# Attention context product: values as a float32 stationary side in four column groups

## The chip, the cores and the metric

The kernel runs on one core of one Trainium2 chip. The metric is the device time of one execution in microseconds; the median of several runs is compared.

## What is computed

Sixteen samples x of 256 tokens by 256 features go through four layers: a conditioned block with one of three routes, a second conditioned block, one transformer layer with 16 heads, and a rotation of pairs. The change is in the transformer layer's attention. Cut to that, the reference is:

```python
x = _ln(src) * (1.0 + scale) + shift
q = (x @ Wq + bq).reshape(B, S, N_HEAD, HEAD_DIM).transpose(0, 2, 1, 3)     # HEAD_DIM = 16
k = (x @ Wk + bk)...;  v = (x @ Wv + bv)...
scores = jnp.einsum('bhqd,bhkd->bhqk', q / math.sqrt(HEAD_DIM), k) + attention_bias
scores = jnp.where(src_mask, -jnp.inf, scores)
probs = jax.nn.softmax(scores, axis=-1)
ctx = jnp.einsum('bhqk,bhkd->bhqd', probs, v).transpose(0, 2, 1, 3).reshape(B, S, D)
x = x + (ctx @ Wo + bo)
```

All inputs and the result are float32.

## The kernel before

The program has four stages, one after the other: `conditioning`, `first_layers`, `attention` and `feed_forward`. The stage `attention` treats the 16 samples one after another, in two lanes of buffers. A sample has 16 units; a unit is a pair of heads by one of two chunks of 128 queries. Four units make a group (four heads, both chunks: `GH` = 4, `GU` = 4).

Each engine runs a fixed list, written out by `run_slots`: one slot for every unit k, and in it the steps of several units at different depths. TensorE does `scores(k+5)`, `turn(k+2)` (four transposes of 128x128 that put keys on the partitions) and `apply(k)`, the context product; VectorE does `add_bias(k+4)` (bias, and the lowest value) and `turned_low(k+1)`; ScalarE does `turned_high(k+1)` and `exps(k+3)`; GpSimd adds the masks to the bias and spreads the keys by head (`k_head`). In certain slots of a sample stand the steps of the next sample (`turn_x`, `queries`, `keys`, `values` and the copies after them, in slots 0 to 12) and the last steps of the one before (`turn_ctx` in slot 2 and `output` in slot 5 of TensorE). Semaphores bind the engines. SP's queue loads biases, masks, weights of the feed-forward, and a copy of the next sample into `b_x_rows` (`copy_x`).

The context product before works in parts of 16 bits. The values of a sample are split into three bfloat16 parts (`v_part`, written by two copies of ScalarE and two subtractions of GpSimd) that lie beside each other with a column of ones: 49 columns a head. The transposed probabilities are split into two float16 parts: `turned_high` (ScalarE, L1114) copies them out of PSUM, `turned_low` (VectorE, L1204) subtracts that copy. For each of two heads, two chunks of keys and two parts, `apply` multiplies once:

```python
last = pe.matmul(ps[:, V_BANK + g, col:col + VW], pT[:, x % NP_, h, (2 * j + kc) * P:(2 * j + kc + 1) * P],
                 v_part[l][:, kc, head, :], start=(kc + h == 0), stop=(kc + h == 2))
```

The probabilities are the stationary side (128x128) and the values the moving one (49 columns), eight products a unit (L1039); queries come out on the partitions. Once a group, `sum_group` adds the three parts (L1212), takes the reciprocal of the ones' column (L1214), and `norm_group` multiplies (two instructions, L1221) into `ctx_rows`. `turn_ctx` (L987) transposes these rows for the output projection.

Plain float32 products (both sides F32, not F32R) stand in the first layers: `to_features` (L515) and `to_rows` (L524) with 256 moving columns; for W_in there are 2 x 2 products for each of the 16 samples. L351, in `conditioning`, is a plain float32 product with 16 stationary and 512 moving columns, two in all. The projections of the attention use F32R in two parts and three products each (`matmul3`, L379 to L381).

Of the kernel before, what the change touches and what calls it, by code (L numbers as in the profile page):

```python
# [23 lines left out]
P = 128  # L24
# [776 lines left out]
def attention(nc, a, t, ps):  # L801
# [13 lines left out]
    VW = 3 * HD + 1  # L815
# [4 lines left out]
    with ExitStack() as ctx:  # L820
# [3 lines left out]
        def sem(name):  # L824
            return ctx.enter_context(nc.semaphore(name))

        x_rows = sb("b_x_rows", [P, TC, D])
# [5 lines left out]
        v_full = sb("b_v_full", [P, TC, D])  # L833
        v_rest = sb("b_v_rest", [P, TC, D])
        v_part = [sb(f"b_v{l}", [P, TC, NH, VW], BF16) for l in range(LANES)]
# [10 lines left out]
        pT = sb("b_pT", [P, NP_, 2, 2 * S], F16)  # L846
        sums = sb("b_sums", [P, 2, TC * GH, HD])
        recip = sb("b_recip", [P, 2, TC * GH])
# [7 lines left out]
            "x_mm", "q_mm", "k_mm", "v_mm", "c_mm", "o_mm", "x_hi", "q_hi", "k_hi", "v_hi", "v_mid", "c_hi",  # L856
            "x_lo", "q_lo", "k_lo", "v_full", "v_rest", "v_lo", "c_lo", "x4", "mask", "x3b")}

        score_mm, scored, exped = sem("b_score_mm"), sem("b_scored"), sem("b_exped")
        turned, t_hi, t_lo, applied = sem("b_turned"), sem("b_t_hi"), sem("b_t_lo"), sem("b_applied")  # L860

        group_read, normed = sem("b_group_read"), sem("b_normed")
# [3 lines left out]
        x_in = sem("b_x_in")  # L866
# [28 lines left out]
        def _(sp):  # L895
# [7 lines left out]
            def copy_x(b):  # L903
                sp.dma_start(x_rows[:, :, :].rearrange("p (o c) d -> p o c d", o=1),
                             t["x3"][:, bass.ds(b, 1), :, :]).then_inc(x_in, 16)

            copy_x(1)
# [7 lines left out]
            def loads(b, more=True):  # L915
                if more:

                    wait_apart(sp, q["x_mm"], b + 1)
                    copy_x(b + 1)
# [14 lines left out]
            loads(B - 1, more=False)  # L934

        @block.tensor
        def _(pe):
# [16 lines left out]
            def turn_x(i, x):  # L954
                if isinstance(i, int) and LANES * i + x == 0:
                    src = t["x3"][:, 0, :, :]
                else:
                    src = x_rows[:, :, :]

                    pe.wait_ge(x_in, 16 * (LANES * i + x // UNITS))  # L960
                    pe.wait_ge(q["v_full"], seq(i, x - UNITS))
# [20 lines left out]
            def turn_ctx(i, x):  # L982
                pe.wait_ge(normed, GROUPS * seq(i, x))
                pe.wait_ge(q["x4"], seq(i, x))
# [40 lines left out]
            def apply(i, x):  # L1025
                u, l = x % UNITS, x // UNITS % LANES
                pair, c = heads(u)
                g = (x // GU) % 2
                if u == 0:
                    pe.wait_ge(q["v_lo"], seq(i, x))  # L1030
                if u % GU == 0:
                    pe.wait_ge(group_read, 2 * (TURN // GU) * i + 2 * (x // GU + 1))
                pe.wait_ge(t_lo, at(i, x) + 2)
                for j in range(2):
                    head = 2 * pair + j
                    col = (c * GH + head % GH) * VW
                    for kc in range(TC):
                        for h in range(2):
                            last = pe.matmul(ps[:, V_BANK + g, col:col + VW], pT[:, x % NP_, h, (2 * j + kc) * P:(2 * j + kc + 1) * P],  # L1039
                                             v_part[l][:, kc, head, :], start=(kc + h == 0), stop=(kc + h == 2))  # L1040
                last.then_inc(applied, 1)

            def slot(k, i, here):
# [536 lines left out]
```

## Time and profile before

| | |
|---|---|
| median of 3 runs | 991.29 us (990.58 to 991.44) |
| profiled execution | 991.4 us, span 989.7 us |
| mean granted clock of TensorE | 0.958 |
| busy: TensorE, VectorE, ScalarE, GpSimd | 891.7, 781.4, 654.6, 652.6 us |

The profile is of one execution on the chip, taken by the hardware profiler. The span goes from its first to its last instruction, the execution's own time has some 1.7 us around that. PE is a matmul on TensorE, PEld a load of its stationary side, DVE VectorE, ACT ScalarE, POOL GpSimd. PEclk is the granted clock as a share of 2.4 GHz. The end of a matmul is modelled and matmuls overlap, so their starts say more than their durations.

### The profile page before, as it was taken

What the parts mean: (1) busy time and instruction counts of PE and PEld (TensorE: products, weight loads), DVE (VectorE), ACT (ScalarE), POOL (GpSimd) and SP (SyncE); (2) the same over time, 40 slices, a digit from 0 to 9 for tenths busy, and PEclk for the clock granted to TensorE, in tenths of its full rate; (3) what the DMA queues carried; (4) which work ended last, traced back from release to release, by engine and by line L of the source; (5) the groups of instructions that cost most, each with busy time, mean ns of one, the idle gap of its engine ahead of it and who ended that gap; (6) DMA issues with size and microseconds to landing.
All of it is one profiled execution on the core that took longest, in us unless ns stands there. A gap on an engine that the chain in (4) does not pass through costs nothing. (4 is left out here: it accounts for less than half of the span.)

```text
span 989.7 us, 22584 instructions
## 1 busy us (share of the span) xinstructions
PE 891.7 (90%) x7349; PEld 793.4 (80%) x7350; DVE 781.4 (79%) x2472; ACT 654.6 (66%) x1346; POOL 652.6 (66%) x702
## 2 busy tenths in 40 slices
PE   4679887888479999999999999999999599999996
PEld 2557676667368888888888888888888499999996
DVE  4368989997549999999999999999999645555552
ACT  2045546555158778888788887888878456666662
POOL 1144656665488878978789787897877136666653
PEclk9589989989789999999999999999999799999999
DMA  8500111000074554545545454464541000000000
GB/s 281 178 22 23 46 41 42 22 23 23 18 240 138 155 168 142 173 128 157 161 142 179 126 165 150 143 189 124 161 134 44 1 11 22 21 21 21 21 22 33
DMA packets 92169, 96.76 MB, mean 98 GB/s; under 512 B 7772, under 2 KB 85508, under 8 KB 91940
## 3 DMA queue, kind: packets, MB, share of 16 engines
q1 hardware_dynamic: 90020, 91.30, 29.4%
q10 hardware_dynamic: 1728, 3.15, 1.0%
q8 instruction: 54, 0.88, 0.4%
q0 software_dynamic: 320, 1.05, 0.3%
q14 instruction: 47, 0.39, 0.1%
HBM read 87.32 MB, written 4.23 MB: 93 GB/s over the span
## 5 line engine op out<-in xcount | busy, mean ns | idle before, releaser
L1108 ACT ACTIVATE b_prob<-b_prob,b_lowest 128x256 f32<-128x256 f32 x512 | 230.9, 502 | 4.4 <-DVE b_lowest L1198 4.4
L1198 DVE CUSTOM_DVE_ANT_0 b_prob<-ps,b_bias 128x256 f32<-128x256 f32 x512 | 194.3, 416 | 21.8 <-PE ps L1015 21.0
L1114 ACT ACTIVATE b_pT<-ps 128x512 f16<-128x512 f32 x256 | 152.0, 594 | 72.2 <-PE ps L1021 67.9
L1287 POOL TENSOR_TENSOR b_bias<-b_bias,b_mask_sum 128x1024 f32<-128x1024 f32 x64 | 152.9, 2390 | 69.1 <-DVE b_k L1168 69.1
L1303 POOL TENSOR_SCALAR b_k_head<-b_k,b_head_rows 128x512 fp32r<-128x512 f32 x256 | 176.1, 705 | 0.0
L1204 DVE TENSOR_TENSOR b_pT<-ps,b_pT 128x512 f16<-128x512 f32 x256 | 172.4, 673 | 1.2 <-ACT b_pT L1114 1.0
L1021 PEld LDWEIGHTS ps<-ident,b_prob 128*128 128x128 f32 x1024 | 125.6, 140 | 38.4 <-ACT b_prob L1108 5.9
L1021 PE MATMUL ps<-ident,b_prob 128*128 128x128 f32 x1024 | 153.6, 272 | 1.4 <-DVE b_pT L1204 1.2
L1013 PE MATMUL ps<-b_k_head,b_q 128*128 128x512 f32 x256 | 135.4, 529 | 2.4 <-DVE b_lowest L1198 1.2
L1015 PE MATMUL ps<-b_k_head,b_q 128*128 128x512 f32 x256 | 101.6, 397 | 0.0
L1014 PE MATMUL ps<-b_k_head,b_q 128*128 128x512 f32 x256 | 101.0, 395 | 0.0
L1039 PE MATMUL ps<-b_v,b_pT 128*128 128x49 bf16 x2048 | 93.1, 184 | 0.8 <-DVE b_pT L1204 0.7
L1039 PEld LDWEIGHTS ps<-b_v,b_pT 128*128 128x128 f16 x2048 | 89.0, 96 | 3.9 <-DVE b_pT L1204 1.1
L379 PE MATMUL ps<-c_h_part,w_ff 128*128 128x256 f32 x256 | 74.2, 290 | 0.8 <-DVE c_h_part L1456 0.8
L380 PE MATMUL ps<-c_h_part,w_ff 128*128 128x256 f32 x256 | 73.5, 287 | 0.0
L381 PE MATMUL ps<-c_h_part,w_ff 128*128 128x256 f32 x256 | 73.4, 287 | 0.0
L379 PE MATMUL ps<-w_ff,c_act_part 128*128 128x256 f32 x256 | 73.0, 285 | 0.0
L381 PE MATMUL ps<-w_ff,c_act_part 128*128 128x256 f32 x256 | 72.5, 283 | 0.0
L380 PE MATMUL ps<-w_ff,c_act_part 128*128 128x256 f32 x256 | 72.4, 283 | 0.0
L1466 DVE TENSOR_TENSOR c_act_part<-c_act,c_act_part 128x512 fp32r<-128x512 f32 x64 | 47.3, 740 | 30.9 <-ACT c_act_part L1427 30.3
L1410 ACT ACTIVATE c_h<-ps,vecs 128x256 f32<-128x256 f32 x32 | 16.4, 561 | 67.1 <-PE ps L1379 67.1
L578 ACT ACTIVATE a_f<-a_v,shift,scale 128x256 f32<-128x256 f32 x64 | 35.1, 596 | 38.7 <-DVE a_v L701 38.5
(210 smaller groups left out, 2399.9 us busy)
## 6 DMA issues: line engine op xcount, KB each, us to landing
b_bias<-in_fside_Bx16xSxS SPq DMA_DIRECT2D x64, 1024.0 KB, 5.6
x_lane<-in_x SPq DMA_DIRECT2D x16, 256.0 KB, 2.7
out<-c_rot SPq DMA_DIRECT2D x16, 256.0 KB, 2.1
b_x_rows<-x SPq DMA_DIRECT2D x15, 256.0 KB, 2.5
a_ada<-ada_scratch ACTq DMA_DIRECT2D x12, 256.0 KB, 3.0
b_ff_raw<-in_ff SPq DMA_DIRECT2D x8, 256.0 KB, 5.9
rows<-in_rows SPq DMA_DIRECT2D x1, 1152.0 KB, 12.2
p_w<-in_L_cond_W SPq DMA_DIRECT2D x1, 1024.0 KB, 9.4
```

Source lines behind the costliest of these rows:

```text
L379: pe.matmul(out, lhs[0], rhs[0], start=first, stop=False)
L380: pe.matmul(out, lhs[0], rhs[1], start=False, stop=False)
L381: return pe.matmul(out, lhs[1], rhs[0], start=False, stop=last)
L1013: pe.matmul(out_, qh, kh, start=(c != 0), stop=False)
L1021: last = pe.transpose(ps[:, T_BANK + x % 2, j * P:(j + 1) * P], prob[:, x % NP_, j * P:(j + 1) * P], t["ident"][:, :])
L1039: last = pe.matmul(ps[:, V_BANK + g, col:col + VW], pT[:, x % NP_, h, (2 * j + kc) * P:(2 * j + kc + 1) * P], v_part[l][:, kc, head, :], s ...
L1108: act.activation(prob[:, r, j * S:(j + 1) * S], prob[:, r, j * S:(j + 1) * S], ACT.Exp, bias=lowest[:, r, j:j + 1], scale=-1.0).then_inc(e ...
L1114: act.activation(pT[:, x % NP_, 0, :], ps[:, T_BANK + x % 2, :], ACT.Copy).then_inc(t_hi, 1)
L1198: dve.tensor_tensor_reduce(prob[:, r, j * S:(j + 1) * S], ps[:, S_BANK + x % 2, j * S:(j + 1) * S], bias[:, u // GU, 2 * (pair % 2) + j, c ...
L1204: dve.tensor_tensor(pT[:, x % NP_, 1, :], ps[:, T_BANK + x % 2, :], pT[:, x % NP_, 0, :], ALU.subtract).then_inc(t_lo, 1)
L1287: pool.tensor_tensor(bias[:, g, :, 1, :], bias[:, g, :, 1, :], mask_sum[l][:, :].rearrange("p (o s) -> p o s", o=1).to_broadcast([P, GH, S ...
L1303: last = pool.tensor_scalar(k_head[:, pair % KM, :, j, :], k_part[l][:, pair // 4, :, :], head_rows[:, head:head + 1], 0.0, ALU.mult, ALU.add)
```

## The change

The values stay float32 (`v_tile`), with a column of ones and zeros up to 32 columns a head, written by VectorE alone. They become the stationary side: the four heads of a group stand in four column groups of 32, and each gives 32 partitions of the result. The transposed probabilities stay float32 too and are the moving side, both chunks of queries at once (256 columns). `apply` runs once a group, with 8 plain float32 products in place of 32 of 16 bits. The result has features on the partitions; ScalarE copies half a sample (two groups) out of PSUM (`half_copy`), TensorE turns it back with four transposes (`turn_back`), and VectorE takes the reciprocal and multiplies (`half_sums`, `half_norm`). The splits of values and probabilities, the sums over parts and `copy_x` are gone; `turn_x` reads the sample where it lies. `turn_ctx`, `output` and the steps bound to them stand one or two slots later. The core of the diff:

```diff
+    VT = 32
+    HALVES = 2
-        v_part = [sb(f"b_v{l}", [P, TC, NH, VW], BF16) for l in range(LANES)]
+        v_tile = [sb(f"b_v{l}", [P, TC, NH, VT]) for l in range(LANES)]
-        pT = sb("b_pT", [P, NP_, 2, 2 * S], F16)
+        NPT = 4
+        pT = sb("b_pT", [P, NPT, 2 * TC, TC, P])
+        ctxT = sb("b_ctxT", [P, 2 * S])
...
-            copy_x(1)
...
             def turn_x(i, x):
+                src = t["x3"][:, x // UNITS, :, :]
+                if x >= UNITS:
+                    pe.wait_ge(q["v_in"], seq(i, x - UNITS))
...
             def turn(i, x):
                 pe.wait_ge(exped, 2 * at(i, x))
-                pe.wait_ge(t_lo, at(i, x))
+                if x >= 2:
+                    pe.wait_ge(copied, at(i, x) - 2)
...
             def apply(i, x):
+                g, l = x // GU, x // UNITS % LANES
+                half = g // 2
+                pe.wait_ge(q["v_in"], seq(i, x))
+                if half >= HALVES:
+                    pe.wait_ge(half_out, half - HALVES + 1)
+                pe.wait_ge(copied, at(i, x))
+                at_ = g % 2 * S
+                for kc in range(TC):
+                    for h in range(GH):
+                        pair = (g * GH + h) // 2
+                        last = pe.matmul(ps[h * VT:(h + 1) * VT, V_BANK + half % 2, at_:at_ + S],
+                                         v_tile[l][:, kc, g % GROUPS * GH + h, :],
+                                         pT[:, pair % NPT, h % 2 * TC + kc, :, :].rearrange("p c q -> p (c q)"),
+                                         start=(kc == 0), stop=(kc == TC - 1))
                 last.then_inc(applied, 1)
+
+            def turn_back(half):
+
+                pe.wait_ge(half_out, half + 1)
+                if half % HALVES == 0 and half:
+                    pe.wait_ge(q["x4"], half // HALVES)
+                if half % HALVES == 1:
+                    pe.wait_ge(normed, half)
+                for c in range(TC):
+                    for g in range(2):
+                        at_ = (c * 2 + g) * P
+                        last = pe.transpose(ps[:, X_BANK, at_:at_ + P], ctxT[:, g * S + c * P:g * S + (c + 1) * P],
+                                            t["ident"][:, :])
+                last.then_inc(half_back, 1)
...
-                    for when, what in ((2, turn_ctx), (5, output)):
+                    for when, what in ((4, turn_ctx), (6, output)):
...
+                if s % 8 == 2 and k - 4 in here:
+                    turn_back((k - 4) // (UNITS // HALVES))
...
-                if k in here:
+                if k in here and k % GU == GU - 1:
                     apply(i, k)
...
             def turned_high(i, x):
+                pair, c = x // TC, x % TC
                 act.wait_ge(turned, at(i, x) + NP_)
-                act.wait_ge(applied, at(i, x))
-                act.activation(pT[:, x % NP_, 0, :], ps[:, T_BANK + x % 2, :], ACT.Copy).then_inc(t_hi, 1)
+                if pair >= NPT:
+                    act.wait_ge(applied, (pair - NPT) // 2 + 1)
+                act.activation(pT[:, pair % NPT, :, c, :], ps[:, T_BANK + x % 2, :].rearrange("p (j q) -> p j q", q=P),
+                               ACT.Copy).then_inc(copied, 1)
+
+            def half_copy(half):
+
+                act.wait_ge(applied, 2 * half + 2)
+                if half:
+                    act.wait_ge(half_back, half)
+                act.activation(ctxT[:, :], ps[:, V_BANK + half % 2, :], ACT.Copy).then_inc(half_out, 1)
...
-                    for when, what in ((0, x_high), (3, q_high), (6, k_high), (11, v_high), (12, v_middle)):
+                    for when, what in ((0, x_high), (3, q_high), (6, k_high)):
...
+                if s % 8 == 1 and k - 3 in here:
+                    half_copy((k - 3) // (UNITS // HALVES))
...
             def v_whole(i, x):
...
+                dve.tensor_tensor(v_rows[:, :, :, 0:HD],
+                                  ps[:, bank_of(i, x, V_BANK), :].rearrange("p (c h d) -> p c h d", c=TC, d=HD),
...
-            def turned_low(i, x):
-                dve.wait_ge(t_hi, at(i, x))
-                dve.tensor_tensor(pT[:, x % NP_, 1, :], ps[:, T_BANK + x % 2, :], pT[:, x % NP_, 0, :],
-                                  ALU.subtract).then_inc(t_lo, 1)
...
+            def half_sums(half):
+
+                back = ps[:, X_BANK, :].rearrange("p (c h f) -> p c h f", c=TC, f=VT)
+                dve.wait_ge(half_back, half + 1)
+                dve.reciprocal(recip[:, half % HALVES, :, :], back[:, :, :, HD]).then_inc(half_recip, 1)
+
+            def half_norm(half):
+                l, at_ = half // HALVES % LANES, half % HALVES * (D // HALVES)
+                back = ps[:, X_BANK, :].rearrange("p (c h f) -> p c h f", c=TC, f=VT)
+                dve.wait_ge(half_recip, half + 1)
+                dve.tensor_tensor(ctx_rows[l][:, :, at_:at_ + D // HALVES].rearrange("p c (h d) -> p c h d", d=HD),
+                                  back[:, :, :, 0:HD],
+                                  recip[:, half % HALVES, :, :].rearrange("p c (h o) -> p c h o", o=1)
+                                  .to_broadcast([P, TC, NH // HALVES, HD]), ALU.mult).then_inc(normed, 1)
...
+                if s % 8 == 2 and k - 4 in here:
+                    half_sums((k - 4) // (UNITS // HALVES))
...
-                    for when, what in ((3, ctx_low), (6, residual)):
+                    for when, what in ((5, ctx_low), (7, residual)):
...
+                if s % 8 == 3 and k - 5 in here:
+                    half_norm((k - 5) // (UNITS // HALVES))
...
-                pool.memset(v_part[l][:, :, :, 3 * HD:VW], 1.0).then_inc(once, 1)
+                pool.memset(v_tile[l][:, :, :, HD + 1:VT], 0.0).then_inc(once, 1)
+                pool.memset(v_tile[l][:, :, :, HD:HD + 1], 1.0).then_inc(once, 1)
...
-                        if pair == 2:
-                            pool.wait_ge(q["v_hi"], n)
-                            pool.tensor_tensor(by_head(v_rest), by_head(v_full), v_part[l][:, :, :, 0:HD],
-                                               ALU.subtract).then_inc(q["v_rest"], 1)
```

## Rows read from the trace of the kernel before

**Rows 1.** The page, part 1: busy us (share of the span) and instructions.
```profile
PE 891.7 (90%) x7349; PEld 793.4 (80%) x7350; DVE 781.4 (79%) x2472; ACT 654.6 (66%) x1346; POOL 652.6 (66%) x702
```

**Rows 2.** Busy time by stretch (us: PE, PEld, DVE, ACT, POOL, PEclk, DMA).
```profile
140.00:160.00 20.00, 18.13 (x94) 15.49 (x92) 15.44 (x49) 11.72 (x21) 12.10 (x14) 1.00 0.14 39
288.00:773.00 485.00, 481.02 (x4782) 422.99 (x4781) 468.59 (x1636) 403.98 (x884) 397.55 (x404) 1.00 0.47 145
```

**Rows 3.** Line L1204 (`turned_low`): duration ns min/median/max, first and last start.
```profile
L1204 DVE TENSOR_TENSOR b_pT<-ps,b_pT x256: 634/680/693, 288.5 to 772.9; 128x512 f16<-128x512 f32 x128
```

**Rows 4.** Timeline of TensorE, 585 to 588 us: start, us taken, instruction.
```profile
585.02 0.39 PE L1008 MATMUL ps<-b_mask,b_masked 128*128 128x512 bf16 x1
...
586.57 0.48 PE L1013 MATMUL ps<-b_k_head,b_q 128*128 128x512 f32 x1
586.89 0.40 PE L1014 MATMUL ps<-b_k_head,b_q 128*128 128x512 f32 x1
587.12 0.39 PE L1015 MATMUL ps<-b_k_head,b_q 128*128 128x512 f32 x1
587.36 0.60 PE L1021 MATMUL ps<-ident,b_prob 128*128 128x128 f32 x4
587.79 0.36 PE L1039 MATMUL ps<-b_v,b_pT 128*128 128x49 bf16 x8
587.99 0.38 PE L1008 MATMUL ps<-b_mask,b_masked 128*128 128x512 bf16 x1
...
587.68 0.36 PEld L1039 LDWEIGHTS ps<-b_v,b_pT 128*128 128x128 f16 x8
```

**Rows 5.** Timeline of TensorE, 568 to 572 us: turn of the context, first projection.
```profile
568.42 0.64 PE L987 MATMUL ps<-ident,b_ctx 128*128 128x128 f32 x4
568.82 0.48 PE L1013 MATMUL ps<-b_k_head,b_q 128*128 128x512 f32 x1
...
570.25 0.37 PE L379 MATMUL ps<-b_x,w_Wq 128*128 128x256 f32 x1
...
571.71 0.39 PE L1008 MATMUL ps<-b_mask,b_masked 128*128 128x512 bf16 x1
```

**Rows 6.** Waits of TensorE, 288 to 773 us: total us, times, longest us.
```profile
PE ps L1013 <- DVE b_lowest L1198: 1.2, 7, 0.2
PE ps L1021 <- DVE b_pT L1204: 1.2, 3, 0.5
...
PEld ps L1021 <- ACT b_prob L1108: 5.9, 20, 0.5
PEld ps L1013 <- DVE b_lowest L1198: 4.0, 15, 0.3
```

**Rows 7.** Groups of instructions, 400 to 720 us: busy us, mean ns | idle.
```profile
L1114 ACT ACTIVATE b_pT<-ps 128x512 f16<-128x512 f32 x167 | 99.1, 594 | 48.2 <-PE ps L1021 45.3
...
L1221 DVE TENSOR_TENSOR b_ctx<-b_sums,b_recip 128x64 f32<-128x64 f32 x82 | 32.1, 430 | 0.0
...
L1212 DVE TENSOR_REDUCE b_sums<-ps 128x128 f32<-128x384 f32 x42 | 23.2, 554 | 0.0
...
L1293 POOL TENSOR_TENSOR b_v_rest<-b_v_full,b_v 128x512 f32<-128x512 f32 x11 | 12.8, 1162 | 5.4 <-ACT b_v L1096 5.4
...
L1214 DVE RECIPROCAL b_recip<-ps 128x8 f32<-128x8 f32 x41 | 8.1, 199 | 0.0
...
L1096 ACT ACTIVATE b_v<-b_v_full 128x512 bf16<-128x512 f32 x11 | 7.1, 647 | 0.0
```

**Rows 8.** Plain float32 products, first layers: timeline of TensorE, then line L515.
```profile
151.64 1.89 PE L515 MATMUL ps<-a_f,w_nr_w 128*128 128x256 f32 x8
153.36 1.90 PE L515 MATMUL ps<-a_f,w_W_in 128*128 128x256 f32 x8
...
L515 PE MATMUL ps<-a_f,w_W_in x128: 379/379/796, 42.2 to 229.4; 128*128 128x256 f32 x128
```

**Rows 9.** Line L351, float32 with 16 stationary columns: ns min/median/max.
```profile
L351 PE MATMUL ps<-p_wada,p_silu x4: 1036/1061/1061, 18.9 to 21.4; 128*16 128x512 f32 x4
```

More of the change, by code:

```diff
@@ L845, in attention @@
         lowest = sb("b_lowest", [P, NP_, 2])
[L846 to L848 removed]
+        NPT = 4
+        pT = sb("b_pT", [P, NPT, 2 * TC, TC, P])
+        ctxT = sb("b_ctxT", [P, 2 * S])
+        recip = sb("b_recip", [P, HALVES, TC, NH // HALVES])
         ctx_rows = [sb(f"b_ctx{l}", [P, TC, D]) for l in range(LANES)]
@@ L855, in attention @@
         q = {n: sem(f"b_{n}") for n in (
-            "x_mm", "q_mm", "k_mm", "v_mm", "c_mm", "o_mm", "x_hi", "q_hi", "k_hi", "v_hi", "v_mid", "c_hi",
-            "x_lo", "q_lo", "k_lo", "v_full", "v_rest", "v_lo", "c_lo", "x4", "mask", "x3b")}
+            "x_mm", "q_mm", "k_mm", "v_mm", "c_mm", "o_mm", "x_hi", "q_hi", "k_hi", "c_hi",
+            "x_lo", "q_lo", "k_lo", "v_in", "c_lo", "x4", "mask", "x3b")}
         score_mm, scored, exped = sem("b_score_mm"), sem("b_scored"), sem("b_exped")
-        turned, t_hi, t_lo, applied = sem("b_turned"), sem("b_t_hi"), sem("b_t_lo"), sem("b_applied")
-        group_read, normed = sem("b_group_read"), sem("b_normed")
+        turned, copied, applied = sem("b_turned"), sem("b_copied"), sem("b_applied")
+        half_out, half_back, half_recip, normed = sem("b_half_out"), sem("b_half_back"), sem("b_half_recip"), sem("b_normed")
         bias_masked = sem("b_bias_masked")
@@ L913, in _, with loads @@
             sp.dma_start(ff_raw[:, :], a["ff"][:, 0:FP]).then_inc(ff_in, 16)
[L915 to L919, printed above, removed]
+            def loads(b):
                 for g in range(GROUPS):
@@ L933, in _ @@
                 sp.dma_start(ff_raw[:, :], a["ff"][:, bass.ds(FP * i + FP, FP)]).then_inc(ff_in, 16)
-            loads(B - 1, more=False)
+            loads(B - 1)
         @block.tensor
@@ L1025, in apply @@
             def apply(i, x):
[L1026 to L1040, printed above, removed]
@@ L1061, in _ @@
                 what(0, 0)
-            pe.wait_ge(once, 3)
+            pe.wait_ge(once, 2 * LANES + 1)
             run_slots(pe, slot)
@@ L1124, in slot @@
                 if k >= 0 and first + UNITS in here:
-                    for when, what in ((0, x_high), (3, q_high), (6, k_high), (11, v_high), (12, v_middle)):
+                    for when, what in ((0, x_high), (3, q_high), (6, k_high)):
                         if s == when:
                             what(i, first + UNITS)
-                if k >= 0 and first - UNITS in here and s == 2:
+                if s % 8 == 1 and k - 3 in here:
+                    half_copy((k - 3) // (UNITS // HALVES))
+                if k >= 0 and first - UNITS in here and s == 4:
                     ctx_high(i, first - UNITS)
-            for what in (x_high, q_high, k_high, v_high):
+            for what in (x_high, q_high, k_high):
                 what(0, 0)
@@ L1230, in slot @@
                     add_bias(i, k + BIAS)
-                if k % GU == 0 and k - 1 in here:
-                    sum_group(i, k - 1)
+                if s % 8 == 2 and k - 4 in here:
+                    half_sums((k - 4) // (UNITS // HALVES))
                 if k >= 0 and first + UNITS in here:
@@ L1262, in _ @@
             pool.sem_inc(score_mm, FREE_KEYS)
-            pool.sem_inc(applied, NP_)
             pool.sem_inc(turned, NP_)
```

69 lines of the change are left out of this document (7 added, 62 removed).

## The prediction, made before the changed kernel was run

> **What bounds the kernel now.** I read the page first. TensorE is busy 90% of the span, VectorE 79%, ScalarE 66% [rows 1]: no engine is far ahead, so the changed stage has to be read by itself. In the stage of the change, 288 to 773 us, TensorE is busy 481 of 485 us, VectorE 469, ScalarE 404, GpSimd 398, and the granted clock is 1.00, the 2.4 GHz level, throughout [rows 2]. Two engines look full there. The subtraction of `turned_low` runs once in each of the 256 units, the first at 288.5 and the last at 772.9 us [rows 3]: 484.4 / 255 = 1.90 us a unit.
>
> Busy time of matmuls overlaps itself, so next I read starts. In a stretch without projections [rows 4] a unit that multiplies no mask runs from 586.57 (first score matmul) to 587.99 (the next unit's mask matmul), 1.42 us, and its starts are 0.32, 0.23, 0.24, then 0.43 for four transposes, then 0.20 for the eight context matmuls. The pair of units from 585.02 to 587.99 takes 2.97, or 1.48 a unit. To this come, per sample of 16 units, four projections of 1.46 (570.25 to 571.71) and two sets of four transposes of 0.40 (568.42 to 568.82) [rows 5]: (5.84 + 0.80) / 16 = 0.42. Together 1.90, which is the period. So TensorE's stream alone sets the time. The waits agree: in 485 us the two longest lines of waits are 2.4 us together for TensorE's matmuls and 9.9 us for its weight loads, partly the same time [rows 6]. VectorE at 97% is nearly a second bound but isn't the one waited for.
>
> **The change, part by part.**
>
> *Removed from VectorE*: `turned_low`, 256 x 0.68 = 174 us [rows 3], and per group of four units the reduction, the reciprocal and two multiplications, (23.2 + 8.1 + 32.1) us in the 42 groups of the window, 1.5 us each, 97 us for 64 [rows 7]. In their place come, for each half sample, a reciprocal and one wider multiplication; each half replaces two groups, so at most half of the 97 comes back. VectorE falls from 469 to 469 - 174 - 97 + 48 = 246 us or less. It was hidden behind TensorE, so this is worth only the waits: between 2.4 and 9.9 us. I take 6.
>
> *Removed from ScalarE and GpSimd*: both copies and both subtractions that split the values, 0.65 and 1.16 us each, once a sample [rows 7]. ScalarE gets one `half_copy` per half, 32 in all, at the 0.59 of the copy L1114 [rows 7]: 19 us, against 2 x 16 x 0.65 = 21 us given up. Its float32 copy of the transposes is read from the same 128x512 of PSUM; L1114 stands for it. Both engines have 80 us of slack and more [rows 2], so I cost these at nothing; without that cover ScalarE would still need under 410 us of the stage. The sample's copy by DMA (`copy_x`) and the order of SP's queue cost nothing either: no wait for a DMA is in [rows 6]. The memsets, now of whole columns, stand at the start ahead of `mask_bits` on GpSimd, where that queue waits for the first keys anyway; I put nothing there.
>
> *Waits moved.* `apply` runs once a group behind the last unit's copy, one unit after that copy is due by the slots; `turn_back` reads a half that ScalarE has copied after it was applied two slots earlier, and VectorE's `half_sums` stands behind `turn_back` with only its own queue behind it. `turn_ctx` and `output` stand later, and the chain between them has two slots as before it had three. What is late next would be scores for VectorE, and that engine then has half its time free. So no wait on TensorE: 0.
>
> *Removed from TensorE*: eight matmuls a unit. By starts 0.20 [rows 4]: 256 x 0.20 = 51.2 us. The weight loads of the same unit cover 0.36 from 587.68 [rows 4], but they begin under the transposes; 0.36 would be 92 us. I take the starts, because the next instruction's start follows them.
>
> *Added to TensorE: `turn_back`*, four transposes of 128x128 for each of 32 halves, at the 0.40 of the same operation [rows 5]: 12.8 us, 15 if the next operand's load shows as well.
>
> *Added to TensorE: the product.* It has 8 matmuls a group, plain float32, 256 columns. The trace has such matmuls in the first layers: the program issues 64 products with W_in, and the trace has 128 records [rows 8], so each is two passes; eight passes stand 1.72 us apart (151.64 to 153.36) [rows 8], 0.215 a pass, 0.43 a matmul, at the same clock of 1.00 [rows 2]. That a narrow stationary side doesn't shorten a pass is in L351: 16 columns, but 1.06 us over 512 columns, with the stationary side in two passes here too (2 products, 4 records) [rows 9]. So a group has 16 passes of 0.215. What no row shows is how many of them run at once when they stand in four column groups. Bounds: all one after another, 16 x 0.215 = 3.44; all four heads side by side, 4 x 0.215 = 0.86. The order of the code is head 0, 1, 2, 3, and each head's two passes follow each other. In every stretch that I read matmuls start in program order. If that holds here, head 0's second pass has to wait for its first, head 1's first pass stands behind it and can start with it, head 1's second pass waits again: two passes overlap, not four. That is 8 x 0.215 + 0.215 = 1.94 a group. To go in and out of the narrow form I add twice the extra start that a change of operand form shows, 586.57 to 586.89 against 586.89 to 587.12, 0.09 [rows 4]: 2.12. Ends of this case: 1.72 with nothing at the edges, 2.66 if each of the eight matmuls shows those 0.09 too.
>
> The TensorE page of the Trainium skill ("TensorE: Matmul & The Clock Gate", Part 3, The mechanism) says that matmuls start and end in strict program order even on different tiles of the array; by that the sum is 1.94 or more. The Trainium skill's page "TensorEngine Tiling (Array Packing)" (Theoretical Speedup) gives up to 4x for a dimension of 32 or less; by that it is 0.86. No row of this trace has two column groups at work, so neither is confirmed here.
>
> *Sum.* 64 x 2.12 = 135.7, + 12.8, - 51.2, - 6, and + 1.5 at the end of the stage, where the last half is copied and turned back before the last `turn_ctx` (0.59 + 0.40, and the longer last product, less the sums that go): +93 us. The profiled execution took 991.4 us around a span of 989.7, the median of the runs is 991.29; so 1084, say **1085 us**. With the ends: 64 x 1.72 + 12.8 - 51.2 - 10 = +62, and 64 x 2.66 + 15 - 51.2 - 2 + 2 = +134: 1053 to 1125.
>
> **The rivals.**
>
> *Four at once.* If each column group takes its instructions independently, a group is 0.86, with the edges 1.04: 66.6 + 12.8 - 51.2 - 6 + 1.5 = +24, 1015 us; ends 0.86 with 10 us of waits regained, +7 (998), and 1.3 with the dearer ends of the other terms, +47 (1038). For it: different heads share nothing but the bank. Against: the order of passes above. Even this is slower, because the old product was only 0.20 a unit, 0.80 a group, and the new one with its share of `turn_back` (0.20) is 1.06 at least.
>
> *One after another.* The four column groups don't overlap at all, so the change doesn't do what it says: 64 x (3.44 + 0.18) = 231.7, + 12.8 - 51.2 - 6 + 1.5 = +189, 1180 us; without the edges and with 10 us of waits regained 1163. For it: every pair of float32 matmuls in the trace does so, but all of them are of one column group.
>
> *Faster.* The old product is worth its weight loads, 0.36 a unit or 1.44 a group, and the new one runs four at once. Place: TensorE between a group's last transposes and the next scores. Price: 64 x 0.86 + 12.8 - 92.2 - 6 + 1.5 = -29, 962 us; with the edges -17, 974. It decides when the new product is under (92.2 - 12.8 + 6 - 1.5) / 64 = 1.31 us a group. Against it: the packed starts of [rows 4], whose sum is the period.
>
> **How the numbers follow.** Two passes at a time 0.52, four at once 0.28, one after another 0.13, faster 0.05, and 0.02 for a mixture that ends within 0.2%, about what a measurement of this kernel can tell from no change. The predicted time is the likeliest case's, 1085. The range takes the first two cases with their ends, about 1000 to 1125, and leaves out the serial case and the faster one. All but the last two cases are slower by more than 0.2%: slower 0.93, same 0.02, faster 0.05.
>
> **What would show it.** TensorE stays over 95% busy in the stage at clock 1.00, with no new wait over a few us; VectorE falls to about half of the stage. The new product has 1024 records of 128x256, and from its first start in a group to the next instruction are about 2.1 us: about 1.0 would show four at once, 3.5 one after another. A second pass that starts with the next head's first pass shows the order argued here. A unit without product takes 1.22 us of starts instead of 1.42; if it shortens by 0.36 the faster case's price is the right one. The prediction is wrong if heads' passes all start together, if the clock falls, or if TensorE begins to wait for a copied half or for VectorE.

## The result, and the profile after

The changed kernel takes 1018.96 us (median of 4 runs, 1018.31 to 1021.19) against 991.37 for the kernel before in the same session. The ratio is 1.0282 [1.0263, 1.0301]: slower, by 27.6 us. The profiled execution took 1018.31 us around a span of 1016.6. The forecast was 1085, range 1000 to 1125: the sign was right, the time lies in the range, but the price was more than three times too high. The time lies outside the ends of the case that was forecast, 1053 to 1125, and within 4 us of the rival "four at once", 1015.

The page's first part, which answers to [rows 1], and then the whole attention stage by stretch, with the columns of [rows 2]:

```profile
PE 912.2 (90%) x6453; PEld 770.2 (76%) x6454; DVE 582.7 (57%) x2024; ACT 653.2 (64%) x1346; POOL 613.4 (60%) x672
```

```profile
288.00:800.00 512.00, 501.06 (x3861) 398.71 (x3859) 269.89 (x1186) 401.53 (x881) 356.33 (x371) 1.00 0.41 130
```

VectorE fell from 469 to 270 us of the stage, and TensorE is still busy 98% of it at a granted clock of 1.00. (The forecast for VectorE was 246 or less. It took whole durations off a busy time, but neighbouring instructions overlap: before, those of the stage's larger groups add up to 568 us in 469 busy. VectorE doesn't set the time, so nothing hangs on this miss.) So the first step held: TensorE's own stream sets the time, and the time must be looked for in its starts.

The transposes of the probabilities stand once in every unit of both kernels, so their first and last start measure the units. The row of the kernel before comes first, that of the changed one second (duration in ns min/median/max, then first and last start):

```profile
L1021 PE MATMUL ps<-ident,b_prob x1024: 270/272/303, 286.7 to 771.9; 128*128 128x128 f32 x171
```

```profile
L1006 PE MATMUL ps<-ident,b_prob x1024: 270/272/329, 285.1 to 799.3; 128*128 128x128 f32 x171
```

That is 485.2 us before and 514.2 after: +29.0. The stage begins 1.6 us earlier, and what follows the last transposes is 0.5 us shorter (217.8 and 217.3). Together +26.9, the difference of the spans. Everything is in the units.

TensorE's timeline of the changed kernel answers to [rows 4, 5]: start, us taken, instruction, and in brackets the idle time before it with what ended it.

```profile
600.99 0.60 PE L1006 MATMUL ps<-ident,b_prob 128*128 128x128 f32 x4
601.43 0.60 PE L1038 MATMUL ps<-ident,b_ctxT 128*128 128x128 f32 x4
601.79 0.47 PE L997 MATMUL ps<-b_k_head,b_q 128*128 128x512 f32 x1
...
603.00 0.38 PE L992 MATMUL ps<-b_mask,b_masked 128*128 128x512 bf16 x1
...
603.91 0.60 PE L1006 MATMUL ps<-ident,b_prob 128*128 128x128 f32 x4
604.44 1.07 PE L1022 MATMUL ps<-b_pT,b_v 128*32 128x256 f32 x16
605.44 0.50 PE L997 MATMUL ps<-b_k_head,b_q 128*128 128x512 f32 x1
...
606.25 0.60 PE L1006 MATMUL ps<-ident,b_prob 128*128 128x128 f32 x4
606.68 0.38 PE L992 MATMUL ps<-b_mask,b_masked 128*128 128x512 bf16 x1
...
607.59 0.60 PE L1006 MATMUL ps<-ident,b_prob 128*128 128x128 f32 x4
607.95 0.48 PE L997 MATMUL ps<-b_k_head,b_q 128*128 128x512 f32 x1
...
609.16 0.38 PE L992 MATMUL ps<-b_mask,b_masked 128*128 128x512 bf16 x1
...
614.15 0.60 PE L1006 MATMUL ps<-ident,b_prob 128*128 128x128 f32 x4
615.36 0.66 PE L1038 MATMUL ps<-ident,b_ctxT 128*128 128x128 f32 x4 [0.61 <-ACT b_ctxT L1112]
```

Four things are to be read there.

- **The product is short.** From its first start to the next instruction it takes 1.00 us (604.44 to 605.44), and its start stands 0.53 behind the transposes where scores follow them by 0.36 (607.59 to 607.95): with this 0.17 it costs 1.17 us a group. Matmuls on 32 columns that stand in a row are called a visit here, and what a visit costs beside its passes, on the way in and out, its edge. The forecast named 2.1 for two passes at a time and about 1.0 for four at once.
- **A unit without product** takes 1.21 us (601.79 to 603.00), against 1.42 before [rows 4] and 1.22 forecast. The pair 606.68 to 609.16 takes 2.48, against 2.97 [rows 4]: 0.245 a unit.
- **`turn_back`** stands 0.36 ahead of the scores behind it (601.43 to 601.79).
- **A wait that was put at nothing**: at 615.36 TensorE has been idle for 0.61 us for the copied half.

How many passes run together is seen when the records of the product are counted in slices of 0.05 us, with the product's own line alone (columns: slice, its length, PE busy and records, PEld busy and records):

```profile
604.42:604.47 0.05, 0.03 (x4) 0.03 (x5) 1.00 0.00 0
604.66:604.71 0.05, 0.05 (x8) 0.03 (x4) 1.00 0.00 0
604.88:604.93 0.05, 0.05 (x8) 0.03 (x4) 1.00 0.51 184
605.10:605.15 0.05, 0.05 (x8) 0.00 (x0) 1.00 0.27 82
```

Four passes begin in the first slice; in each later one four begin while four are still ending. Sixteen passes are four waves, one every 0.216 us.

TensorE's waits over the stage, which answer to [rows 6] (total us, times, longest):

```profile
PEld ps L997 <- DVE b_lowest L1197: 13.6, 33, 0.4
PEld ps L1038 <- ACT b_ctxT L1112: 13.6, 16, 0.9
...
PE ps L1038 <- ACT b_ctxT L1112: 9.8, 16, 0.6
...
PE ps L1022 <- ACT b_pT L1104: 0.8, 1, 0.8
```

Sixteen waits, one a sample, come from the copy of a half. ScalarE's timeline shows that the engine wasn't too busy for it:

```profile
612.29 0.60 ACT L1070 ACTIVATE b_x<-ps 128x512 fp32r<-128x512 f32 x1
613.43 0.60 ACT L1104 ACTIVATE b_pT<-ps 128x512 f32<-128x512 f32 x1 [0.54 <-PE ps L1006]
613.93 0.90 ACT L1096 ACTIVATE b_prob<-b_prob,b_lowest 128x256 f32<-128x256 f32 x2
614.73 0.58 ACT L1112 ACTIVATE b_ctxT<-ps 128x512 f32<-128x512 f32 x1
```

The half's last product had started at 610.60 and TensorE had gone on at 611.60. But `half_copy` stands in its slot behind the copy of later transposes, for which ScalarE waits 0.54 us, and behind two exponentials. It ends at 615.31, and `turn_back` starts 0.05 later.

### The profile page after: what moved, and what is told of

Read it like the earlier page. It is cut to its first block and busy times, and to the rows that moved or that the text cites. A ratio compares the mean times of both kernels' runs of the same rounds, so it can differ in the third digit from the quotient of the medians.

```text
span 1016.6 us, 20301 instructions
## 1 busy us (share of the span) xinstructions
PE 912.2 (90%) x6453; PEld 770.2 (76%) x6454; DVE 582.7 (57%) x2024; ACT 653.2 (64%) x1346; POOL 613.4 (60%) x672
## 5 line engine op out<-in xcount | busy, mean ns | idle before, releaser
L1197 DVE CUSTOM_DVE_ANT_0 b_prob<-ps,b_bias 128x256 f32<-128x256 f32 x512 | 197.0, 422 | 233.9 <-PE ps L999 233.3
L1104 ACT ACTIVATE b_pT<-ps 128x512 f32<-128x512 f32 x256 | 152.7, 597 | 107.1 <-PE ps L1006 107.0
L1278 POOL TENSOR_SCALAR b_k_head<-b_k,b_head_rows 128x512 fp32r<-128x512 f32 x256 | 173.3, 697 | 20.7 <-PE ps L999 20.7
L1022 PE MATMUL ps<-b_pT,b_v 128*32 128x256 f32 x1024 | 68.5, 385 | 0.8 <-ACT b_pT L1104 0.8
L1441 DVE TENSOR_TENSOR c_act_part<-c_act,c_act_part 128x512 fp32r<-128x512 f32 x64 | 47.3, 740 | 29.8 <-ACT c_act_part L1402 28.6
L997 PEld LDWEIGHTS ps<-b_k_head,b_q 128*128 128x128 f32 x256 | 49.1, 192 | 14.9 <-DVE b_lowest L1197 13.6
L999 PEld LDWEIGHTS ps<-b_k_head,b_q 128*128 128x128 f32 x256 | 48.4, 189 | 11.2
```

Of the source, the lines that this page charges most:

```text
L997: pe.matmul(out_, qh, kh, start=(c != 0), stop=False)
L999: pe.matmul(out_, ql, kh, start=False, stop=True).then_inc(score_mm, 1)
L1104: act.activation(pT[:, pair % NPT, :, c, :], ps[:, T_BANK + x % 2, :].rearrange("p (j q) -> p j q", q=P), ACT.Copy).then_inc(copied, 1)
L1197: dve.tensor_tensor_reduce(prob[:, r, j * S:(j + 1) * S], ps[:, S_BANK + x % 2, j * S:(j + 1) * S], bias[:, u // GU, 2 * (pair % 2) + j, c ...
L1278: last = pool.tensor_scalar(k_head[:, pair % KM, :, j, :], k_part[l][:, pair // 4, :, :], head_rows[:, head:head + 1], 0.0, ALU.mult, ALU.add)
```

## The experiments

The theory after this reading: **(1)** passes in the four column groups run four at a time, so the product costs about 0.87 us and its edge 0.3; **(2)** the late copy costs some 10 us; **(3)** the old product was cheap, 0.20 to 0.25 us a unit. Rivals: two passes at a time, as forecast, or an effect of the order of the heads; a wait that moves instead of going away; an old product worth its weight loads. Each kernel is compared with the kernel before on the same chip; differences to the changed kernel are of medians, so they are good to 2 or 3 us.

**The product twice** (its result is the same).

```diff
-                for kc in range(TC):
-                    for h in range(GH):
+                for _again in range(2):
+                    for kc in range(TC):
+                        for h in range(GH):
```

> The changed kernel with each group's product issued twice in a row (the second overwrites the first with the same values). Theory A, the four column groups work side by side: the second product adds four passes of 0.217 us a group, 64 x 0.87 = +56 us, about 1075. Theory B, two passes at a time as forecast (the waves of four in the trace would then be an effect of the records): 64 x 1.74 = +111 us, about 1130.

Measured: 1072.81 us, 1.0827 [1.0809, 1.0845]. The second product costs 53.85 / 64 = 0.84 us a group, within the noise four waves of 0.216. The timeline has eight waves in one run:

```profile
608.16 1.93 PE L1023 MATMUL ps<-b_pT,b_v 128*32 128x256 f32 x32
610.02 0.66 PE L949 MATMUL ps<-ident,x 128*128 128x128 f32 x4
```

Two at a time, 1.72 a product, is out for this order. It also gives the edge: the first product costs 1.17, the second 0.84.

**The two loops exchanged**, so that a head's two key chunks follow each other in one column group.

```diff
-                for kc in range(TC):
-                    for h in range(GH):
+                for h in range(GH):
+                    for kc in range(TC):
```

> The changed kernel with the loops of the product swapped: both key chunks of one head follow each other, then the next head. Same work. Theory A1, each column group takes its own instructions as they come, whatever stands between them: unchanged, 1019 within 4 us. Theory A2, matmuls start in program order and a group of columns is busy for one matmul (both passes): head 1 can only start with head 0's second matmul, five matmuls of 0.43 us instead of two, 64 x 1.3 = +83 us, about 1102. Theory A3, single passes start in program order: 13 passes instead of 4, 64 x 1.95 = +125 us, about 1144.

Measured: 1023.49 us, 1.0318 [1.0301, 1.0335], 4.5 above the changed kernel. This order ought to have made the forecast's argument at its strongest, and it hardly matters: two matmuls of one column group may stand one behind the other without holding up the next group. (By the ratios it is 3.6 us, and the intervals touch; by the starts a product takes 1.02 us in place of 1.00.)

```profile
600.03:600.08 0.05, 0.04 (x4) 0.05 (x6) 1.00 0.00 0
600.48:600.54 0.06, 0.06 (x8) 0.05 (x4) 1.00 1.03 307
```

Here too four passes begin in the first slice. They must be of four column groups, since one group alone takes 0.216 us for each pass (next run). So heads 1 to 3 have started while head 0's second matmul, which stands ahead of theirs in the program, still waits for its group; the second matmuls start in the second slice, two waves later. Matmuls on different column groups needn't start in program order.

**Eight further products, all in column group 0**, ahead of the real ones (their results are overwritten).

```diff
+                for kc in range(TC):
+                    for h in range(GH):
+                        pair = (g * GH + h) // 2
+                        pe.matmul(ps[0:VT, V_BANK + half % 2, at_:at_ + S],
+                                  v_tile[l][:, kc, g % GROUPS * GH + h, :],
+                                  pT[:, pair % NPT, h % 2 * TC + kc, :, :].rearrange("p c q -> p (c q)"),
+                                  start=True, stop=True)
                 for kc in range(TC):
```

> The changed kernel with eight further products a group, of the same operands, all sent to the first column group ahead of the real ones, which overwrite them. Theory A, the gain comes from different column groups: these eight run one after another, 16 passes of 0.217 us, 64 x 3.47 = +222 us, about 1241. Rival, a pass with 32 stationary columns is itself cheaper and the column group doesn't matter: +56 us as with a second product in four groups, about 1075.

Measured: 1239.62 us, 1.2505 [1.2484, 1.2525]: 220.66 / 64 = 3.45 us a group, 16 passes of 0.216. Beside the 0.84 of the second product above that is 4.1 times. So one column group alone runs its passes one after another, and four groups run four. The Trainium skill ("TensorEngine Tiling (Array Packing)", Theoretical Speedup) gives up to 4x for a dimension of 32 or less; these two runs agree within their noise.

The same timeline shows the order of starts (L1022 the extra products, L1029 the real ones):

```profile
606.46 3.42 PE L1022 MATMUL ps<-b_pT,b_v 128*32 128x256 f32 x15
609.51 0.42 PE L1029 MATMUL ps<-b_pT,b_v 128*32 128x256 f32 x3
609.72 0.38 PE L1022 MATMUL ps<-b_pT,b_v 128*32 128x256 f32 x1
609.75 1.21 PE L1029 MATMUL ps<-b_pT,b_v 128*32 128x256 f32 x13
```

The run of fifteen extra passes ends at 609.88, and a record is 0.38 long, so the fifteenth, the first pass of the last extra matmul, starts at 609.50. The other groups' first real passes start right behind it, at 609.51, ahead of that matmul's second pass at 609.72. For 3 us the other three groups had stood idle behind matmuls for group 0: matmuls are handed to the column groups in program order, and one that finds no room in its group holds up all behind it. But the order is one of matmuls and not of passes, and it is one of handing out and not of starts: the first real matmul in the program is for group 0 and still waits there when the three others start.

**Four matmuls of a head in a row**, which tells how many may wait in one column group.

```diff
-                for kc in range(TC):
-                    for h in range(GH):
+                for h in range(GH):
+                    for kc in (0, 1, 0, 1):
```

> The changed kernel with the loops of the product swapped and every head's pair of matmuls issued twice: four matmuls of one head, then four of the next; the same work as the doubled product of the first set (1073 us). Theory A, column groups have queues of their own of any length: 1073 to 1078. Theory B, matmuls are handed out in program order and a column group holds one running matmul and one waiting one: a head's fourth matmul can be handed out only when its third starts at 0.86 us, so each next head starts 0.86 later; a group's products end after 3 x 0.86 + 1.73 = 4.3 us instead of 1.73, 64 x 2.6 = +166 over the doubled one, about 1240.

Measured: 1244.1 us, 1.2546 [1.2525, 1.2567]. The same 16 matmuls a group take 1072.81 in the one order and 1244.1 in the other; a group's product takes 4.5 us to the next instruction here:

```profile
609.64 4.59 PE L1022 MATMUL ps<-b_pT,b_v 128*32 128x256 f32 x32
614.16 0.66 PE L949 MATMUL ps<-ident,x 128*128 128x128 f32 x4
```

That is the time of a column group with room for one running and one waiting matmul, each with both its passes: two in a row cost next to nothing, with four in a row the third stops the stream for every group. The place where the second head comes in shows the same:

```profile
610.50:610.52 0.02, 0.02 (x1) 0.00 (x0) 1.00 0.43 154
610.53:610.55 0.02, 0.02 (x3) 0.02 (x2) 1.00 1.07 205
```

Up to 610.52 one pass runs by itself. At 610.53, 0.89 us behind the first start, two begin together: head 0's fifth, with which its third matmul starts and its fourth becomes the waiting one, and head 1's first. With no room for a waiting matmul head 1 would have to wait for the start of the fourth, two passes later, and with room for two it would start two passes sooner.

**The copy of a half one slot earlier.**

```diff
-                if s % 8 == 1 and k - 3 in here:
-                    half_copy((k - 3) // (UNITS // HALVES))
+                if s % 8 == 0 and k - 2 in here:
+                    half_copy((k - 2) // (UNITS // HALVES))
```

> The changed kernel with ScalarE's copy of a half one slot earlier (slot 0 instead of 1 of every eight). Theory: once a sample TensorE stands before the transposes that turn the half back and waits some 0.6 to 0.8 us for that copy; it sets the time, so 16 waits go: -10 to -12.5 us, 1007 to 1009. Rival: the wait is taken back within the sample because other work is late too: unchanged, 1019.

Measured: 1005.71 us, 1.0153 [1.0132, 1.0174], 13.25 faster than the changed kernel, and a little more than expected. The wait is gone and none has come in its place:

```profile
PE ps L1022 <- ACT b_pT L1104: 0.8, 1, 0.8
PE ps L1038 <- ACT b_ctxT L1112: 0.7, 1, 0.7
PE ps L1006 <- ACT b_prob L1096: 0.6, 1, 0.6
```

So 13 of the 27.6 us were this one slot of ScalarE.

**Each product in two visits**, on top of the earlier copy: the four products of the first key chunk ahead of the unit's transposes, the other four behind them.

```diff
+                if k in here and k % GU == GU - 1:
+                    apply(i, k, 0)
                 if k + TURNS in here:
                     turn(i, k + TURNS)
                 if k in here and k % GU == GU - 1:
-                    apply(i, k)
+                    apply(i, k, 1)
```

> The kernel with the earlier copy, with each group's product cut in two: the four products of the first key chunk before the unit's four transposes, the four of the second chunk behind them. Same instructions, one more visit to the narrow form per group. Theory A, every visit pays an edge of its own, in and out, as the timeline of the changed kernel shows it (transposes to product 0.53 against 0.36 to scores, and product to scores 1.00 against four waves of 0.216): 0.31 a visit, 64 x 0.31 = +20, so 1026 us, between 1021 and 1030. Theory B, the edge as it was forecast, 0.18 a visit: +11.5, 1017. Theory C, the edge is nothing of the form but a wait that the next work covers: 1006 to 1009.

Measured: 1025.43 us, 1.0341 [1.0319, 1.0363], 19.72 above the kernel with the earlier copy: 0.308 us a visit (0.29 by the ratios).

```profile
600.10 0.40 PE L999 MATMUL ps<-b_k_head,b_q 128*128 128x512 f32 x1
600.42 0.64 PE L1021 MATMUL ps<-b_pT,b_v 128*32 128x256 f32 x8
601.00 0.65 PE L1006 MATMUL ps<-ident,b_prob 128*128 128x128 f32 x4
601.58 0.64 PE L1021 MATMUL ps<-b_pT,b_v 128*32 128x256 f32 x8
602.15 0.50 PE L997 MATMUL ps<-b_k_head,b_q 128*128 128x512 f32 x1
```

Two waves would be 0.43, but the next instruction starts 0.58 and 0.57 later. The edge was forecast at 0.18 a visit. The Trainium skill ("TensorEngine Tiling (Array Packing)", Key Properties) says that a change of the tiling mode drains TensorE; a fixed price for each visit agrees with it, but no run here shows that a drain is what it pays for.

**The kernel before with its old product twice.**

```diff
-                for j in range(2):
+                for j in (0, 1, 0, 1):
```

> The kernel before with each unit's eight context matmuls issued twice in a row, the second over the first. Theory, as the prediction took it: TensorE sets the time and the product is worth the spacing of its starts, 0.20 us a unit: 256 x 0.20 = +51 us, about 1043. Rival: it is worth its weight loads, 0.30 to 0.36 a unit: +77 to +92 us, 1069 to 1084. If TensorE did not set the time: less than +20 us.

Measured: 1036.2 us, 1.0455 [1.0438, 1.0473]: 45.1 / 256 = 0.176 us a unit, nearer to 0.20 than to the 0.36 of the weight loads. The rival "faster", which needed 0.36, is out.

**The kernel before without `turned_low`**; the low parts of the probabilities are left out, and both parts' products multiply the high one.

```diff
-                if k + PARTS in here:
-                    turned_low(i, k + PARTS)
```

> The kernel before without the subtraction of turned_low on VectorE; TensorE does the same eight matmuls a unit, with the high part of the probabilities in place of the low one. Leaves out: the low parts. Theory, TensorE alone sets the time: only its waits go, -2 to -10 us, 981 to 989. Rival, VectorE at 97% was a second bound: its 174 us would be worth more, -20 us or beyond.

Measured: 983.5 us, 0.992 [0.9904, 0.9937], 7.6 us less. VectorE falls to 72% of the stage (342 of 477 us), TensorE is busy 476 of the 477:

```profile
288.00:765.00 477.00, 475.92 (x4755) 421.86 (x4754) 341.97 (x1384) 399.21 (x883) 397.96 (x405) 1.00 0.48 147
```

VectorE at 97% was no second bound; all that its relief can give here is 7.6.

**Can the freed VectorE pay for the loss?** The masks of the first query chunk are a matmul of 128x512 on TensorE. Four kernels, all with the earlier copy, add them on VectorE instead. First, one addition of 128x1024 a group:

```diff
-                if c == 0:
-                    pe.matmul(out_, masked[:, :], mask[l][:, :].rearrange("p (o s) -> p o s", o=1).to_broadcast([P, 2, S]),
-                              start=True, stop=False)
...
+                dve.tensor_tensor(bias[:, u // GU, :, 0, :], bias[:, u // GU, :, 0, :],
+                                  mask_first[l][:, :].rearrange("p (o s) -> p o s", o=1).to_broadcast([P, GH, S]),
+                                  ALU.add).then_inc(first_masked, 1)
```

> The changed kernel with the copy of a half one slot earlier (1005.7 us in the first set) and with the masks of the first query chunk added to the bias by VectorE (64 additions of 128x1024) instead of by a matmul in every second unit. Theory: TensorE sets the time, VectorE has half its time free; by the starts a pair of units with a mask takes 2.48 us and one without 2.28, so 128 x 0.20 = -26 us, about 980, under the kernel before. Rival: VectorE's additions of some 1.2 us delay the scores' readers and TensorE waits: 990 or more.

Measured: 996.54 us, 1.0053 [1.0032, 1.0074]. That is 9 us less than with the copy alone and 16 more than expected: TensorE now waits 10.9 us for VectorE's lowest values. The long addition seemed to be in the way, so it was cut into one of 128x256 a unit:

```diff
-                dve.tensor_tensor(bias[:, u // GU, :, 0, :], bias[:, u // GU, :, 0, :],
-                                  mask_first[l][:, :].rearrange("p (o s) -> p o s", o=1).to_broadcast([P, GH, S]),
+                dve.tensor_tensor(bias[:, u // GU, u % GU, 0, :], bias[:, u // GU, u % GU, 0, :], mask_first[l][:, :],
                                   ALU.add).then_inc(first_masked, 1)
```

> As the run with the masks moved to VectorE (996.5 us), but each addition of 128x1024 cut into four of 128x256, one after each unit's bias. Theory: there TensorE waited 10.9 us for VectorE's lowest values and its weight loads 17.9, because one addition took up to 2.2 us at a stretch; cut up, they fit between two units: -11 to -18 us, 979 to 986, below the kernel before. Rival: VectorE's work beside GpSimd's is slower in sum, cut or not, and the waits stay: 993 or more.

Measured: 1019.39 us, 1.0284 [1.0266, 1.0301], worse by 23. The addition has a median of 790 ns and a longest of 2311, where its shortest takes 411. The timeline of VectorE and GpSimd shows why:

```profile
599.04 2.40 POOL L1283 TENSOR_TENSOR b_bias<-b_bias,b_mask_sum 128x1024 f32<-128x1024 f32 x1 [5.86 <-DVE b_k L1161]
...
600.03 1.68 DVE L1205 TENSOR_TENSOR b_bias<-b_bias,b_mask_first 128x256 f32<-128x256 f32 x1
601.42 3.31 POOL L1290 TENSOR_SCALAR b_k_head<-b_k,b_head_rows 128x512 fp32r<-128x512 f32 x4
...
602.33 0.41 DVE L1205 TENSOR_TENSOR b_bias<-b_bias,b_mask_first 128x256 f32<-128x256 f32 x1
```

The addition that meets GpSimd's own addition takes 1.68 us and ends 0.28 behind that one (601.72 and 601.44); a later one takes 0.41. In the whole trace all 64 that start during one of GpSimd's bias additions (L1283) end 0.28 to 0.29 us behind it, and the 40 that meet no instruction of GpSimd take 0.41 to 0.42. The Trainium skill ("SBUF — State Buffer", SBUF: two separate sides) says that a VectorE operation with two operands in SBUF and a GpSimd operation that reads SBUF take their common pair of ports by an exclusive lock for a whole instruction; these rows agree.

The same with the product ahead of the unit's transposes (the two steps of TensorE exchanged) asks whether the edge depends on the neighbour:

```diff
-                if k + TURNS in here:
-                    turn(i, k + TURNS)
                 if k in here and k % GU == GU - 1:
                     apply(i, k)
+                if k + TURNS in here:
+                    turn(i, k + TURNS)
```

> The kernel of the run before in this set, with the product issued ahead of the unit's transposes in place of behind them. In the changed kernel 0.09 us pass between the end of the last transpose's columns and the product's first load, and as much behind it. Theory: that is the price of changing between 128 and 32 stationary columns, whatever stands beside it: within 4 us of the run before. Rival: it belongs to the transposes: 64 x 0.09 = -6 us or more.

Measured: 1018.68 us, 1.0276 [1.0258, 1.0293], the same as without the exchange. In both VectorE is busy some 470 of 502 us and TensorE only 479, with waits of 13 us for VectorE's lowest values, so this says little; the two visits above say more.

Last, all masks on VectorE, 128x512 a unit, and GpSimd's bias additions (L1283 above) taken away:

```diff
-                            pool.tensor_tensor(bias[:, g, :, 1, :], bias[:, g, :, 1, :],
-                                               mask_sum[l][:, :].rearrange("p (o s) -> p o s", o=1).to_broadcast([P, GH, S]),
-                                               ALU.add).then_inc(bias_masked, 1)
...
+                dve.tensor_tensor(bias[:, u // GU, u % GU, :, :], bias[:, u // GU, u % GU, :, :], mask_both[l][:, :, :],
```

> The changed kernel with the copy of a half one slot earlier and all masks added to the bias by VectorE, 128x512 after each unit; GpSimd's 64 additions of 2.39 us and the mask matmuls are gone. Theory: in the two runs with VectorE's additions these waited for GpSimd's additions to end (128x256 took 0.41 us alone and up to 1.9 beside one); with those gone TensorE's saving of 26 us shows: 978 to 988, below the kernel before. Rival: VectorE's additions wait for GpSimd's k_head instructions (0.70 us) just as well, and VectorE becomes the bound: 1000 or more.

Measured: 991.59 us, 1.0006 [0.9996, 1.0016]: as fast as the kernel before, 14 us less than with the copy alone, and some 4 us short of the expected 978 to 988. The additions are back at a median of 689 ns for twice the size. What is short may be the 7.1 us that TensorE still waits for VectorE's lowest values; no run tells. No complete version of these beats the kernel before.

## Why the prediction was right or wrong

- **TensorE's stream sets the time, VectorE is no second bound**: right. TensorE is busy 98% of the stage, and leaving `turned_low` [rows 3] out of the kernel before gave 7.6. That a narrow stationary side doesn't shorten a pass was right too: 0.216 us with 32 columns in one group.
- **The new product, 2.12 us a group: wrong, and the main miss.** The step that failed is "head 1's second pass waits again: two passes overlap, not four". It took the order that rows show for matmuls as an order of passes. The runs show matmuls handed out in order, with both passes of a matmul left to its column group, which holds one running and one waiting. So four passes run together. The Trainium skill's rule that matmuls start and end in strict program order ("TensorE: Matmul & The Clock Gate", Part 3, The mechanism) differs from the measured starts once the loops are exchanged, where heads 1 to 3 start ahead of head 0's second matmul; the measurement decides. "By that the sum is 1.94 or more" was my inference from the rule, and it fails as well: the changed kernel's own order needs no start out of order for its 0.84. Measured: 0.84 + 0.31 = 1.15, 73.6 us for 64 groups instead of 135.7. This term alone is 62 us too high.
- **The edge, 0.18 a group: too low.** 0.31 a visit, 8 us in all. It was priced from a change of operand type in the whole array, which is another thing.
- **No wait for the copied half, 0: wrong**, in the other direction by 13.25 us. Two slots between `apply` and `turn_back` were counted as cover; what ScalarE's slot held ahead of the copy wasn't.
- **The old product, 0.20 a unit: about right.** Twice the product gave 45.1 us. In the changed kernel a unit lost 0.245, 62.7 us for 256 where 51.2 were forecast: with the product its change of neighbour goes too (the unit's transposes take 0.43 ahead of it [rows 4] and 0.36 ahead of scores).
- **`turn_back`, 12.8 us**: the unit's transposes ahead of it take 0.44 (600.99 to 601.43 in the timeline) and it takes 0.36 itself, where transposes with scores behind them take 0.36 in all. That is 0.44 more, 32 times, 14.1.
- **Stalls, 6**: 7.6 by the run without `turned_low`. **The tail, +1.5**: -0.5, and -1.6 at the entry of the stage.

The terms as measured: 73.6 + 14.1 + 13.3 - 62.7 - 7.6 = +30.7 in the units, where the transposes' rows give +29.0; with entry and tail +28.6 against +26.9. The remaining 1.7 us aren't assigned. The price of the stalls is from the kernel before, so that it adds to the others is argued, not shown.

The rival "four at once" had each of these terms but the wait (+24). That its 1015 came within 4 us is in part luck: its product and `turn_back` were 8 us too cheap, the old product, the stalls, the entry and the tail gave back 17 more than it took, and the wait of 13 that it lacks made up for most of that. Nor does the range speak for the case that was forecast: the time lies in it because it took in this rival's ends as well. Two of the signs of being wrong that the prediction names came: passes of all heads start together, and TensorE waits for a copied half. The rival's argument, "different heads share nothing but the bank", stood in the text. It was given 0.28 because program order seemed to speak against it. An order seen between instructions of one place on the array was carried over to several.

## What to carry to other kernels

Price a product by the starts it adds to its engine, not by its number of instructions: 32 cheap products of 16 bits were replaced by 8 of float32, and the 8 with the transposes that turn them back cost more, even four at a time. Small products in several column groups pay a fixed price for each visit, so put as many as there is room for in one visit, and interleave the groups with at most two matmuls of one group in a row. A step that frees a transfer between engines belongs at the earliest slot where its input is there: read what stands ahead of it on its engine, since here one slot was worth half of the whole loss.

## What the runs showed of the hardware

- A column group holds one running and one waiting float32 matmul with both passes: 16 matmuls a group took 1072.81 us interleaved over the column groups and 1244.1 with four of a group in a row; with two in a row a product took 1.02 us in place of 1.00 (4.5 us in the medians).
- Matmuls are handed to the column groups in program order, but one that waits in its group is overtaken: with two of a head in a row the four heads' first passes start within 0.05 us, ahead of the first head's second matmul.
- The visit to 32 columns costs 0.31 us beside its passes (19.72 us for 64 further visits).
- An addition on VectorE with both operands in SBUF took 0.41 us alone and up to 2.31 us beside GpSimd's additions, and ended 0.28 us behind the addition that it met.
